# Evacuating the first projection group of each slot with ScalarE instead of VectorE

### What does this kernel compute?

```python
def _L0_attn_ref(x, Wq, Wk, Wv, Wo):          # NH, NKV, D = 16, 4, 64; WINDOW = 1024
    q = (x @ Wq.T).reshape(b, s, NH, D)
    k = (x @ Wk.T).reshape(b, s, NKV, D)
    v = (x @ Wv.T).reshape(b, s, NKV, D)
    ...
    scores = SOFTCAP * jnp.tanh(scores / SOFTCAP)      # SOFTCAP = 30
    mask = (j <= i) & (j > i - WINDOW)
    p = jax.nn.softmax(jnp.where(mask, scores, NEG), axis=-1)
    o = jnp.einsum('bhqk,bkhd->bqhd', p, v).reshape(b, s, NH * D)
    return o @ Wo.T
def _L0_ffn_ref(x, W1, b1, W2, b2):           # d_ff = 4096
    Wq1 = _quantize(W1)      # gamma = mean |W|, then clip(round(W / (gamma + EPS)), -1, 1)
    Wq2 = _quantize(W2)
    h = jax.nn.relu(jnp.einsum('bsd,fd->bsf', x, Wq1) + b1)
    return jnp.einsum('bsf,df->bsd', h, Wq2) + b2
x = _layernorm(x + _L0_attn_ref(...))         # x is (4, 4096, 1024)
x = _layernorm(x + _L0_ffn_ref(...))
```

### What was edited?

ScalarE copies the first fill group of a slot out of PSUM if it is a projection: 28 of the 48 projection groups that lie in slots. It does so behind the exp of the slot and ahead of the tanh of the next one. VectorE keeps the second group of each slot, and the eight projections that come ahead of the slots. The counters that TensorE waits on follow the engine that copies.

```diff
@@ group_table
-            order.append((item, "s" if item[0] == "f1" and pos in (0, 2) else "v"))
+            by_scalar = (item[0] == "f1" and pos in (0, 2)) or (item[0] in ("k", "v", "q") and pos == 0)
+            order.append((item, "s" if by_scalar else "v"))
@@ scores (TensorE)
                 if qt % 4 == 0 and t == 0:
-                    evacuated(("q", blk + 2, p * 4 + 3))
+                    for ch in range(p * 4, p * 4 + 4):
+                        evacuated(("q", blk + 2, ch))
@@ p_scalar
+            def project(it):
+                kind, cb, j = it
+                n = GROUP[it][0]
+                scalar.wait_ge(sem["g"], n + 1)
+                if kind == "k":
+                    dst = KT[:, j * CTX + cb * 512: j * CTX + cb * 512 + 512]
+                elif kind == "v":
+                    dst = Vv[:, (cb * 4 + 2 * j) * 256: (cb * 4 + 2 * j) * 256 + 512]
+                else:
+                    dst = QT_r[:, cb - 2, j, :]
+                scalar.copy(dst, gps[n % 2][:, :]).then_inc(sem["ga"], 1)
@@ the slots of p_scalar
-                if c >= 1 and len(FILL[c - 1]) > 2 and FILL[c - 1][2][0] == "f1":
+                if c >= 1 and len(FILL[c - 1]) > 2 and GROUP[FILL[c - 1][2]][1] == "s":
                     relu(FILL[c - 1][2])
 ...
-                if FILL[c] and FILL[c][0][0] == "f1":
-                    relu(FILL[c][0])
+                if FILL[c] and GROUP[FILL[c][0]][1] == "s":
+                    if FILL[c][0][0] == "f1":
+                        relu(FILL[c][0])
+                    else:
+                        project(FILL[c][0])
```

### Where does the old version spend its time?

How to read it: one execution, slowest core, us unless ns; L and a number is a source line. 1 busy time by engine, 2 the same in 40 slices (tenths; PEclk the granted TensorE clock), 3 DMA queues, 4 the chain that set the end, 5 groups by cost and what they waited for, 6 DMA issues and landing times.

```text
span 1177.8 us, 14482 instructions; the slowest of 8 cores (1161.1 to 1177.8 us)
## 1 busy us (share of the span) xinstructions
PE 949.6 (81%) x4836; PEld 381.9 (32%) x4836; DVE 540.9 (46%) x688; ACT 615.7 (52%) x471; POOL 239.2 (20%) x277
## 2 busy tenths in 40 slices
PE   2384687975873999587899789899898999999990
PEld 1141233321321333232333233333333444444440
DVE  1041567564747773344645533134463425733125
ACT  0282587883772999465778667666666200012000
POOL 1010000754202002566500006000000510006004
PEclk9697699997986999798999889999999999999996
DMA  9929765678402661766501102321111262213211
GB/s 147 198 43 159 225 216 198 205 256 283 123 1 74 235 218 55 271 218 214 200 29 36 45 28 98 135 81 46 36 55 36 72 237 86 72 55 116 99 36 72
DMA packets 48935, 147.42 MB, mean 125 GB/s; under 512 B 6624, under 2 KB 6624, under 8 KB 46816
## 3 DMA queue, kind: packets, MB, share of 16 engines
q1 hardware_dynamic: 34128, 85.66, 22.6%
q0 software_dynamic: 14736, 60.83, 19.0%
HBM read 141.22 MB, written 18.87 MB: 136 GB/s over the span
## 4 chain that ended last, share of the span: by engine, by line
PE 53%; DMA 18%; DVE 12%; ACT 6%; issue 5%; POOL 4%; DVEq 0%; POOLq 0%; ACTq 0%; SPq 0%
PE gps L522 14%; PE gps L536 14%; DMA qld<-w2P 7%; PE pvO L602 5%; DMA qin<-w1P 5%; PE spsP L576 4%; PE pvD L608 4%; PE gps L494 3%; ACT Pst L673 3%; DMA wv_bf<-wvP 3%; PE gps L511 2%; PE spsP L584 2%; POOL qld L404 2%; DVE den_sb L694 2%; ACT Tst L658 2%
## 5 line engine op out<-in xcount | busy, mean ns | idle before, releaser
L658 ACT ACTIVATE Tst<-spsP 128x1024 f32<-128x1024 f32 x288 | 281.0, 1023 | 184.7 <-PE spsP L576 116.9
L673 ACT ACTIVATE Pst<-Tst,cm 128x3072 bf16<-128x3072 f32 x96 | 274.0, 2854 | 13.3 <-PE pvD L608 0.9
L522 PE MATMUL gps<-QT,ring 128*128 128x512 bf16 x1024 | 238.4, 390 | 33.8 <-DVE QT L754 25.1
L536 PE MATMUL gps<-hT,ring 128*128 128x512 bf16 x1024 | 234.3, 386 | 14.9 <-DVE hT L794 9.7
L522 PEld LDWEIGHTS gps<-QT,ring 128*128 128x128 fp8e4 x1024 | 98.7, 100 | 168.9 <-issue 64.3
L576 PE MATMUL spsP<-QT,KT 64*128 64x512 bf16 x576 | 105.8, 399 | 55.2 <-ACT Tst L658 51.7
L536 PEld LDWEIGHTS gps<-hT,ring 128*128 128x128 fp8e4 x1024 | 98.2, 99 | 146.2 <-issue 37.9
L602 PE MATMUL pvO<-Pst,Vv 128*64 128x512 bf16 x576 | 121.3, 413 | 22.9 <-DVE QT L696 22.7
L644 ACT ACTIVATE hT<-gps,b_sb 128x512 bf16<-128x512 f32 x67 | 45.8, 683 | 170.8 <-PE gps L522 170.6
L608 PE MATMUL pvD<-Pst,vrep 128*64 128x512 bf16 x576 | 119.7, 407 | 0.0
L794 DVE TENSOR_SCALAR hT<-gps,b_sb 128x512 bf16<-128x512 f32 x61 | 45.5, 746 | 154.4 <-PE gps L522 154.4
(11 more groups left out here) (72 smaller groups left out, 694.0 us busy)
## 6 DMA issues: line engine op xcount, KB each, us to landing
qin<-w1P SPq DMA_DIRECT2D x32, 512.0 KB, 7.4
qld<-w1P POOLq DMA_DIRECT2D x32, 512.0 KB, 5.4
qin<-w2P SPq DMA_DIRECT2D x32, 512.0 KB, 5.5
ring<-w1q SPq DMA_DIRECT2D x64, 256.0 KB, 2.6
qld<-w2P POOLq DMA_DIRECT2D x32, 512.0 KB, 5.4
ring<-w2q SPq DMA_DIRECT2D x64, 256.0 KB, 2.7
ring<-wob SPq DMA_DIRECT2D x32, 256.0 KB, 3.7
xb<-xP POOLq DMA_DIRECT2D x6, 1024.0 KB, 22.1
```

Of the source, the lines that this page charges most:

```text
L522: mm = tensor.matmul(out[:, :], weight(tile, (fc % 2) * 8 + dc), QT_r[:, k, dc, :], start=(dc == 0), stop=(dc == DCH - 1))
L536: mm = tensor.matmul(out[:, :], weight(tile, fc % 16), hT[:, fc * 512:(fc + 1) * 512], start=(fc == 0), stop=(fc == NFC - 1))
L658: scalar.activation(Tst[:, (T % 3) * 1024:(T % 3 + 1) * 1024], spsP[T % 2][:, :], AF.Tanh, scale=1.0 / 240.0).then_inc(sem["tanh"], 1)
L673: scalar.activation(Pst[c % 2][:, :], Tst[:, :], AF.Exp, bias=cm30[:, :], scale=30.0).then_inc(sem["expd"], 1)
```

### How long did it take before?

| what | value |
|---|---|
| the profiled execution, its own time | 1179.37 us |
| its span on the slowest core (cores from 1161.1 to 1177.8) | 1177.8 us |
| busy share of TensorE, VectorE, ScalarE, GpSimd | 81%, 46%, 52%, 20% |
| VectorE's copy of one q group, 128x512 float32 to bfloat16 | 0.68 us |
| chain that ended last | TensorE 53%, DMA 18%, VectorE 12%, ScalarE 6% |

### What was expected?

DMA (84 to 128 us), VectorE (128 to 160) and ScalarE (201 to 245) were taken to bound the projection slots in turn. 5.4 us gained less 3 us lost gave 2.4 us gained: 1179 us, range 1169 to 1188 us.

### What happened to the run time?

Slower: a run takes 0.59% more time than it did.

The changed kernel takes 1189.53 us (median of four runs; the profiled execution 1187.08 us) against 1182.37 us for the kernel before; one run of each was 6 to 7% longer than the others (1252 and 1276 us) and counts in the medians, but not in the ratio. The ratio is 1.0059, with a 95% interval of 1.0039 to 1.0078: slower by some 7.0 us (0.0059 of 1182), where 1179 us was forecast.

What follows compares the result with a forecast made beforehand.

Steps and rivals of the forecast that it cites:

- The loads stay where they are: From 84 to 128 us the DMA, busy 0.99, sets the pace; with loads unmoved, taking copies from VectorE buys little.
- VectorE loses a copy of 0.68 us per slot and gains 3.4 us by it, and 2 us more since projections no longer stand behind a gamma step: 5.4 us: From 128 to 160 us, VectorE's backlog: five copies fewer give 3.4 us, projections not behind gamma reductions 2 us more.
- ScalarE loses 3 us, from 201 to 245 us: From 201 to 245 us, ScalarE nearly full: six copies, 4.1 us, against 6.2 us idle; 3 us lost.
- TensorE's waits for VectorE's copies will shrink, but most of that ends in the next DMA wait: In the projection slots, TensorE's waits of 16.7 and 11.9 us shrink, but most of that ends in DMA waits.
- The other side: Most of 15 slots pace by ScalarE, growing 0.683 us each, some 8 us net: 1187 us; chance of slower 0.28.

### Why was the prediction wrong?

The forecast was 1179 us, 2.4 us of gain; measured were 7.0 us of loss. The main cause is a change of order on VectorE that the edit brings with it. The program runs in slots, each with three tanh and one exp of ScalarE and up to two projection groups. Between its copies VectorE works on the weights, in gamma steps (a reduction of |W| each) and quant steps (a rounding each). The rule that slips such a step in ahead of a copy or between two copies counts VectorE's copies, and with one of them gone the steps moved behind the slot's second copy and behind the normalisation. With ScalarE's copies kept and only VectorE's old order put back, the kernel took 1181.42 us, ratio 1.0006 (0.9983 to 1.0030), against 1.0059 (1.0039 to 1.0078) for the change as made. So the trade that was meant comes out near nothing, and the order adds some 6 us to it. The order is not costly by itself: in the kernel before it cost 1.0016 (0.9999 to 1.0033). It is so together with ScalarE's copies.

- *The loads stay where they are.* This is the step that failed. The gamma loads are issued as gamma steps end, and the gamma steps moved: the first began at 84.6 us in place of 71.4 us, and the fifth gamma load, which waits for it, was issued at 85.9 us in place of 72.7 us (means of the eight cores; 72.2 us with the old order back). The load of the output weights, for which TensorE waits, is issued 1.8 us behind the 41st gamma step and went from 269.7 to 279.1 us; with the old order back it was 271.3 us.

- *VectorE loses a copy of 0.68 us per slot and gains 3.4 us by it, and 2 us more since projections no longer stand behind a gamma step: 5.4 us.* The relief is real, and of about this size. With VectorE copying all groups beside a spare copy on ScalarE, the ratios were 1.0057 in the old order and 1.0128 in the new, against 1.0006 and 1.0059 with VectorE relieved, so about 0.5 to 0.7% (6 to 8 us, of which some 2.5 us may be the dearer spare copy). What the term took for granted is that the projections' freedom costs nothing: it was bought by the gamma and quant steps, which now stand behind a copy that waits for TensorE. The second quant step began 5.85 us behind the first, in place of 2.54 us.

- *ScalarE loses 3 us, from 201 to 245 us.* Too small, and put in one stretch only. A copy takes 0.585 us, less than the 0.683 us taken for it, but in most slots it also waits for its group: of three slots in a row from 145 to 164 us, one waited 0.42 us and one 1.18 us. The slot grew from 6.32 to 6.83 us between the 9th and the 13th exp (143 to 170 us), where the prediction charged nothing for it. A spare copy with the same wait, added to the kernel before, cost 1.0057 (1.0038 to 1.0077), up to 6.8 us; some 2.5 us of that may be the spare copy's own excess.

- *TensorE's waits for VectorE's copies will shrink, but most of that ends in the next DMA wait.* They did shrink, from 28.6 to 18.1 us, but what came back are the waits of the V product for the normalisation, 9.6 to 16.8 us, and of the scores for tanh, 4.8 to 12.7 us. With the old order put back these were still 13.8 and 12.7 us and nothing was lost, so they don't explain the loss.

- *The other side: a slot paced by ScalarE grows by the copy and its wait, which makes 1187 us.* The time came near to it, in part by luck: slots did grow, but with the slots just as long (6.87 us) and VectorE's order kept, no loss was left that is clear of the noise, since VectorE's relief made up for it.

Why order and copies together cost more than each alone (1.0128 against 1.0057 and 1.0016) is shown in its effect and not in its cause. In the kernel before, the new order made the first gamma step 11 us late and the first quant step only 0.5 us; beside ScalarE's copies it made the first gamma step 13 us late and the first quant step 2.6 us (means of the cores, the changed kernel against the one with the old order put back), and beside the spare copies 15 and 5.6 us. A cause that fits, and that no run singles out: a step behind the second copy starts when that group is done, with ScalarE's copy in the slot the group is done later, and where the slots are short other waits hide the shift. Putting the old order back in the gamma slots alone or in the quant slots alone gave 1.0022 and 1.0025, each with an interval too wide to say which of the two costs more.

### What carries over to other kernels?

When work is moved off an engine that runs several streams in one program order, read what rule placed the other streams between the moved pieces: the order of what stays can change without a line of it being edited, and here that cost more than the move (some 6 us against a trade near nothing). Look for the stream that releases loads further on, since a delay of it reaches everything that waits for those loads; and when pricing the engine that takes the work, add its wait for the data to the duration of the instruction.

### What did the runs show of the hardware?

A ScalarE instruction can begin before the one ahead of it has ended in the profile: in the changed kernel the copy at 155.28 us starts 0.09 us before the end of the exp ahead of it (152.52 + 2.85), and the next tanh at 155.75 us 0.09 us before the end of the copy. So a copy of 0.56 us added only 0.29 us (0.38 less the 0.09 us between exp and tanh in the kernel before) to a slot whose group was ready. A spare copy of the same shape, added to the kernel before and for whose end the next tanh waits, added 0.50 us (0.59 less 0.09). The Trainium skill, "ScalarE: Activation LUTs", section "What ACT_TABLE_LOAD costs", states that back-to-back ACTIVATEs overlap by about 93 ns; the trace agrees with its 0.09 us, here between an ACTIVATE and a copy (CAST in the profile).

The copy without a bias operand took 0.585 us from PSUM and 0.618 us from SBUF, and the relu of the same shape with a bias tile 0.683 us in the kernel before, so the relu was a fair but high stand-in for it.
